# Decoded fields in the edge records, three buffer sets in the sum by source, and layer 1's messages built in PSUM

## The chip, the cores and the metric

The kernel runs on one core of a Trainium2 chip. The core has five engines with instruction streams of their own: TensorE (PE in the profile; its weight loads are PEld), VectorE (DVE), ScalarE (ACT), GpSimd (POOL) and SyncE (SP, which here only issues DMAs). They share the on-chip SBUF; PSUM is the smaller memory that TensorE writes its products into, and DVE and ACT can read and write it too. The metric is the device time of one execution in microseconds (us), as the median of several runs.

## The reference

Four graph layers run one after another on 12500 nodes with 48 features and 400000 edges. The change touches layer 1 and what the layers behind it read. Layer 1 computes a message for each edge and sums the messages by the edge's source node:

```python
src, dst = (edge_index[0], edge_index[1])
gate = jax.nn.silu(edge_attr @ W1.T + b1) @ W2.T + b2
ei = emb[atom_z[src]]
ej = emb[atom_z[dst]]
adapt_logit = jnp.sum(ei * (ej @ adaptW.T), axis=-1, keepdims=True)
gate = gate + adapt_logit
cw = jnp.where(distances < CUTOFF, 0.5 * (jnp.cos(jnp.pi * distances / CUTOFF) + 1.0), 0.0)
mj = node_mult[dst]
msg = gate * h[dst] * (cw * mj)[:, None]
agg = jax.ops.segment_sum(msg, src, num_segments=N)
tot = jax.ops.segment_sum(mj, src, num_segments=N)
agg = agg / jnp.clip(tot, 1e-08, None)[:, None]
```

After it come x = h + agg, a layer norm, and layers 2 (gather by source, sum by destination) and 3 (the same, with one of four relations for each edge).

## The kernel before

The edges come sorted by destination. Partition p of the 128 holds edges p*3125 to p*3125+3124, so an edge column is one edge on each partition. The stages are functions called one after another from `gnn`, each in a block of its own, so a stage ends when its last engine ends. Each engine's instructions run in the order in which they are written; engines meet at semaphores. `Steps` makes each DVE instruction wait for the one before it.

**gather_max** is layer 0. Beside its own work ACT's DMA queue writes zeros over `records_dram` (`clear_records`, 128 pieces) and over other buffers.

**layer1_edges** runs over 130 groups of B = 24 edge columns and a last one of 5. For each group SP loads the attributes, the node rows (`spread`) and the embeddings into one of two sets s. TensorE and ACT compute the gate in three pieces k of SB = 8 columns: four transposes into `tp`, ACT's copy to `attrT`, a product into `hp`, ACT's Silu to `hidden`, and four products into `gp`. `tp`, `hp` and `gp` have two PSUM banks each. DVE (`group`) fills the node rows with 24 steps (L1378), forms `logit` (L1382, L1384) and `coef`, and then waits at L1388 until the scatters of two groups ago have landed. Behind that wait it writes the edge weight and an integer code into the record (L1389, L1390), the slot (L1391), and for each piece adds `logit` to the gate (L1396, out of PSUM), multiplies by the node row (L1400) and by `coef` (L1401) into `message` in SBUF. Last it splits all 24 columns of `message`, 49 values each, into three bf16 parts whose sum is the fp32 value: cast (L1405), subtract (L1407), cast, subtract, cast. POOL then issues 24 scatters (L1347, an indirect DMA each) that put the 128 records of a column at their slots in `records_dram`; the slots stand in order of the source. A record is 76 words: 74 of message parts, the weight and the code. The code packs the source within its block (7 bits), the relation (2), the destination within its block (7), the destination's block (7), and a valid bit at 23.

**sum_messages** reads the records back in 139 batches of Q = 4 groups of 8 x 128 records (`ring`, RS = 2 sets). The order of work in it is set by the loops of each engine:

- SP loads batch g when `summed` and `side_w` tell that batch g-2 is done with the set.
- DVE runs `decode` of batch g+1 and then `place` of batch g. `decode` takes the code apart (L1613 to L1622), writes `r.scode` and `r.kind`, which layers 2 and 3 read, and compares 18 of the 32 columns with iota into one-hot rows (L1623). `place` unpacks the destination and its block (L1631 to L1639), loads the four block offsets into registers (`load_offsets`), looks up where the group goes (L1642, four times), computes the index (L1645 to L1649) and, when `summed` tells that TensorE is done, adds the four sums to `acc` (L1653).
- ACT makes the other 14 one-hot columns (L1569, Abs, then L1575, Relu), and between the two copies the weights into `side` (L1572).
- TensorE sums with 96 products a batch (L1591), the first 48 behind DVE's columns and the rest behind ACT's.
- POOL scatters `side` with four indirect DMAs (L1555) when `side_w` and `side_ready` allow.

**load_side** reads `side` back for layer 2, weights and destination codes apart.

The lines that carry the work of the change, before it:

```python
step(v.tensor_tensor(gate[:, 0:n, :], gate[:, 0:n, :], row[:, s, b:b + n, 0:H], ALU.mult))          # L1400
step(v.tensor_copy(part, message[:, 0:nb, :]))                                                       # L1405
step(v.tensor_tensor(message[:, 0:nb, :], message[:, 0:nb, :], part, ALU.subtract))                  # L1407
```

Of the kernel before, what the change touches and what calls it, by code (L numbers as in the profile page):

```python
# [14 lines left out]
ALU = mybir.AluOpType  # L15
# [7 lines left out]
P = 128  # L23
# [25 lines left out]
SIDE = 17  # L49
W0 = H + EM  # L50
WX = H + 1 + EM
WM = -(-3 * (H + 1) // 2)
WR = WM + 2
# [1161 lines left out]
def layer1_edges(nc, c, sem):  # L1215
# [7 lines left out]
    with ExitStack() as ctx:  # L1223
# [4 lines left out]
        prod, logit, coef, gate = sb("prod", [P, B, EM]), sb("logit", [P, B]), sb("coef", [P, B]), sb("gate", [P, SB, H])  # L1228
        rec, slot = sb("rec", [P, 2, B, WR]), sb("slot", [P, 2, B], I32)
        message = sb("message", [P, B, H + 1])  # L1230
# [5 lines left out]
        ps = lambda n: [ctx.enter_context(nc.psum_tensor(f"e1{n}{s}", [P, 512], F32)) for s in range(2)]  # L1236
        tp, hp, gp_ps = ps("tp"), ps("hp"), ps("gp")
# [41 lines left out]
        def _(pe):  # L1279
# [6 lines left out]
            def group(i, s, nb):  # L1286
                pe.wait_ge(attr_in[s], i * 16 + 16)
                for k in range(-(-nb // SB)):
                    u, q = i * (2 * KB) + (s * KB + k), (s * KB + k) % 2
                    pairs = min(SB // 2, -(-(nb - k * SB) // 2))  # L1290
                    pe.wait_ge(turned_back, u + 1)
                    for m in range(pairs):
                        b = k * SB + 2 * m
                        last = pe.transpose(tp[q][0:2 * A, m * P:(m + 1) * P], attr[:, s, b:b + 2, :].rearrange("p b a -> p (b a)"), r.ident[:, :])  # L1294
                    last.then_inc(turned, 1)
                    pe.wait_ge(turned_back, u + 3)
                    pe.wait_ge(act_done, u + 1)
                    pe.matmul(hp[q][0:2 * H, 0:pairs * P], lhsT=w1[:, :], rhs=attrT[:, q, 0:pairs * P], start=True, stop=True).then_inc(hid, 1)  # L1298
# [12 lines left out]
        def _(act):  # L1311
# [10 lines left out]
            def group(i, s, nb):  # L1322
                for k in range(-(-nb // SB)):
# [4 lines left out]
                    act.activation(attrT[:, q, 0:n], tp[q][0:2 * A, 0:n], ACT.Copy).then_inc(turned_back, 1)  # L1328
                    act.wait_ge(gated, u + 1)
                    act.wait_ge(hid, u + 3)  # L1330
                    act.activation(hidden[0:2 * H, q, 0:n], hp[q][0:2 * H, 0:n], ACT.Silu, bias=b1[:, :]).then_inc(act_done, 1)
# [27 lines left out]
        def _(v):  # L1359
# [8 lines left out]
            step(v.memset(rec[:, :, :, :], 0.0))  # L1368
            v.wait_ge(first_row, 16)

            def group(i, s, nb, first=False):
                g = i * 2 + s
                cols = bass.ds(g * B, nb)
                step(v.tensor_scalar(same[:, s, 0:nb], r.same[:, cols], 1.0, None, ALU.mult))
# [13 lines left out]
                step(v.tensor_scalar(message[:, 0:nb, H], row[:, s, 0:nb, H], 1.0, None, ALU.mult))  # L1388
                step(v.tensor_scalar(rec[:, s, 0:nb, WM], r.w[:, cols], 1.0, None, ALU.mult))  # L1389
                step(v.tensor_scalar(rec[:, s, 0:nb, WM + 1], r.code[:, cols], 1.0, None, ALU.mult))  # L1390
                step(v.tensor_scalar(slot[:, s, 0:nb], r.pos_i[:, cols], 0.0, None, ALU.add))  # L1391
                for k in range(-(-nb // SB)):
                    u, q = i * (2 * KB) + (s * KB + k), (s * KB + k) % 2
                    n, b = min(SB, nb - k * SB), k * SB
                    v.wait_ge(gated, u + 3)
                    ins = v.tensor_tensor(gate[:, 0:n, :], gp_ps[q][:, 0:n * H].rearrange("p (b f) -> p b f", f=H),  # L1396
                                          bc(logit[:, b:b + n].unsqueeze(2), 2, H), ALU.add)
                    step(ins)
                    v.sem_inc(gate_used, 1)  # L1399
                    step(v.tensor_tensor(gate[:, 0:n, :], gate[:, 0:n, :], row[:, s, b:b + n, 0:H], ALU.mult))  # L1400
                    step(v.tensor_tensor(message[:, b:b + n, 0:H], gate[:, 0:n, :], bc(coef[:, b:b + n].unsqueeze(2), 2, H), ALU.mult))  # L1401

                for k in range(3):
                    part = thirds[:, s, 0:nb, k * (H + 1):(k + 1) * (H + 1)]
                    step(v.tensor_copy(part, message[:, 0:nb, :]))  # L1405
                    if k < 2:
                        step(v.tensor_tensor(message[:, 0:nb, :], message[:, 0:nb, :], part, ALU.subtract))  # L1407
# [3 lines left out]
            with v.Fori(1, NI) as i:  # L1411
                step.enter(i - 1, 2 * (1 + B + 3 + 4 + 3 * KB + 5))
# [77 lines left out]
def sum_messages(nc, c, sem, acc):  # L1490
# [6 lines left out]
    RS = 2  # L1497
# [3 lines left out]
    SUM, DELTA = H + 1, NB  # L1501
# [951 lines left out]
```

## Time and profile before

| | us |
|---|---|
| median of 3 runs | 15977.57 |
| lowest and highest | 15970.0, 15980.97 |
| the profiled execution, its own time | 15978.54 |
| its span in the trace | 15976.8 |
| layer1_edges, first to last scatter | 4670.6 to 9026.6 |
| sum_messages, first load issued to its end | 9045.9 to about 10700 |

Over the whole span PE is busy 9867.2 us (62%), DVE 9680.7 (61%), POOL 9446.2 (59%) and ACT 6446.3 (40%). These are averages over stages with different limits, so they say little of any one stage. A row with a pair "busy, mean ns" gives the time in which an instruction of the group ran, and how long one took; what stands behind the bar is the idle time of that engine ahead of them, and who ended it ("issue" means that the engine waited for nothing the profile shows). Idle time of an engine that is not the last to be ready costs nothing.

### The profile page before, as it was taken

To read this page: it belongs to the slowest core of one execution; us is meant where nothing else is said; L and a number is where in the kernel's file an instruction comes from. 1 tells how busy PE (TensorE), PEld (TensorE's weight loads), DVE (VectorE), ACT (ScalarE), POOL (GpSimd) and SP (SyncE) were. 2 spreads that over 40 slices of the span, in tenths; PEclk is the share of its full clock that TensorE was granted. 3 is DMA by queue.
4 is the path that set the end of the run, shared out by engine and by line. 5 is a ranking of instruction groups with operands and counts; after the bars stand their busy time and mean duration, and the time that the engine had idled before them with its cause. 6 is when DMAs were issued, how large, how long until landed. Compare 5 with 4: busy or idle time off the path is not lost. (4 is left out here: it accounts for less than half of the span.)

```text
span 15976.8 us, 341278 instructions
## 1 busy us (share of the span) xinstructions
PE 9867.2 (62%) x102874; PEld 7524.9 (47%) x102877; DVE 9680.7 (61%) x24673; ACT 6446.3 (40%) x12653; POOL 9446.2 (59%) x9803
## 2 busy tenths in 40 slices
PE   4988889999724444444444333328866756667777
PEld 3766666666412222222222233326655645556667
DVE  3222234444246666666666577776766689999996
ACT  1555544444201111111111255535658844456664
POOL 2777777777557777777777544433540024456664
PEclk9999999999855555555555555558985555589998
DMA  3444444444333333333333233323456668843332
GB/s 101 157 152 147 151 143 150 153 147 149 103 84 123 122 123 123 123 123 123 123 123 123 91 108 110 109 80 117 158 148 185 191 202 268 268 138 96 95 96 65
DMA packets 929543, 2153.13 MB, mean 135 GB/s; under 512 B 277077, under 2 KB 294453, under 8 KB 911822
## 3 DMA queue, kind: packets, MB, share of 16 engines
q1 hardware_dynamic: 494774, 1070.80, 22.3%
q0 software_dynamic: 313120, 589.46, 12.0%
q10 hardware_dynamic: 121592, 492.18, 8.5%
q8 instruction: 26, 0.43, 0.0%
q14 instruction: 31, 0.25, 0.0%
HBM read 1066.31 MB, written 1085.40 MB: 135 GB/s over the span
## 5 line engine op out<-in xcount | busy, mean ns | idle before, releaser
L1347 POOL DMA_INDIRECT records_dram<-e1rec,e1slot x3125 | 3403.6, 1089 | 990.0 <-issue 951.1
L652 POOL DMA_INDIRECT g0ring<-rows_dram,g0idx x3125 | 2985.4, 955 | 1232.6 <-issue 934.5
L1302 PE MATMUL e1gp<-e1w,e1hidden 97*128 97x96 f32 x3126 | 786.4, 433 | 2146.3 <-DVEq L1399 1935.4
L906 DVE SCALAR_TENSOR_TENSOR g0state<-g0state,g0flag,g0ring 128x48 f32<-128x48 f32 x3125 | 840.8, 269 | 1950.0 <-DMA g0ring<-rows_dram,g0idx 1868.7
L1302 PEld LDWEIGHTS e1gp<-e1w,e1hidden 97*128 97x128 f32 x3126 | 695.8, 327 | 2777.8 <-issue 2141.4
L2190 DVE TENSOR_SCALAR t3hot<-r_iota,t3small 128x512 bf16<-128x512 bf16 x3892 | 1536.3, 462 | 19.7
L2176 PE MATMUL t3ps<-t3ring,t3hot 128*128 128x144 bf16 x17792 | 1210.8, 227 | 536.1 <-DVE t3hot L2190 536.1
L2129 POOL DMA_INDIRECT granules_dram<-g3rows,g3idx x556 | 540.1, 971 | 1625.3 <-DVE g3idx L2098 1601.1
L2244 POOL TENSOR_TENSOR acc<-acc,t3part 128x192 f32 x1668 | 1102.3, 661 | 641.0 <-ACT t3part L2220 435.0
L2176 PEld LDWEIGHTS t3ps<-t3ring,t3hot 128*128 128x128 bf16 x17792 | 1108.3, 98 | 638.5 <-DVE t3hot L2190 638.4
L1328 ACT ACTIVATE e1attrT<-e1tp 80x512 f32<-80x512 f32 x391 | 231.8, 593 | 2885.5 <-PE e1tp L1294 2885.5
L1555 POOL DMA_INDIRECT side_dram<-s1side,s1didx x556 | 670.2, 1205 | 980.6 <-DVEq L1648 837.0
L1591 PE MATMUL s1ps<-s1ring,s1hot 128*128 128x49 bf16 x13344 | 602.3, 218 | 1045.3 <-DVE s1hot L1623 797.8
L1591 PEld LDWEIGHTS s1ps<-s1ring,s1hot 128*128 128x128 bf16 x13344 | 569.2, 119 | 1079.2 <-issue 813.2
L2054 PE MATMUL g3got<-r_big,g3hot 128*128 x13344 | 730.7, 215 | 495.2 <-DVE g3hot L2071 411.5
L1378 DVE SCALAR_TENSOR_TENSOR e1row<-e1row,e1same,e1spread 128x81 f32<-128x81 f32 x3125 | 958.5, 307 | 126.7 <-DMA e1spread<-spread_dram 9.0
L802 PE MATMUL g0ps<-g0score,g0arena 11*128 11x196 bf16 x3172 | 910.5, 359 | 107.9 <-DMA g0arena<-codes_dram 107.4
L734 ACT ACTIVATE g0arena<-g0ps 128x784 bf16<-128x784 f32 x792 | 653.0, 824 | 802.2 <-PE g0ps L804 706.8
L1298 PE MATMUL e1hp<-e1attrT,e1w 80*96 80x512 f32 (+1 forms) x782 | 790.4, 1114 | 267.1 <-ACT e1attrT L1328 267.1
L1819 POOL DMA_INDIRECT granules_dram<-g2rows,g2idx x556 | 538.2, 968 | 688.3 <-ACT g2rows L1807 466.3
L2054 PEld LDWEIGHTS g3got<-r_big,g3hot 128*128 128x128 bf16 x13344 | 632.8, 116 | 593.0 <-issue 562.2
L1787 DVE TENSOR_SCALAR g2hot<-g2codes,r_part 128x1024 bf16<-128x1024 f32 x556 | 713.2, 1283 | 288.9 <-PE g2codes L1738 277.2
(403 smaller groups left out, 25859.4 us busy)
## 6 DMA issues: line engine op xcount, KB each, us to landing
records_dram<-g0zero ACTq DMA_DIRECT2D x128, 1320.5 KB
s1ring<-records_dram SPq DMA_DIRECT2D x139, 1216.0 KB, 7.1
granules_dram<-e1zero ACTq DMA_DIRECT2D x128, 1251.0 KB, 7.0
t2ring<-granules_dram SPq DMA_DIRECT2D x556, 288.0 KB, 3.0
t3ring<-granules_dram SPq DMA_DIRECT2D x556, 288.0 KB, 2.8
g3codes<-dst_codes_dram SPq DMA_DIRECT2D x556, 256.0 KB
spread_dram<-g0zero ACTq DMA_DIRECT2D x130, 1012.5 KB
e1spread<-spread_dram SPq DMA_DIRECT2D x130, 972.0 KB
```

What stands on the lines that cost most here:

```text
L652: gp.indirect_dma_start(ring[:, s, b, :], None, d.rows0, bass.IndirectOffsetOnAxis(ap=idx[:, s, b:b + 1], axis=0)).then_inc(gathered[s], 16)
L802: pe.matmul(ps[:, o:o + 2 * NB], lhsT=codes[0:11, q, e:e + P], rhs=score[:, 0:2 * NB], start=True, stop=True)
L906: v.scalar_tensor_tensor(state[:, s, b, :], prev, flag[:, s, b:b + 1], ring[:, s, b, 0:H], ALU.min, ALU.max).then_inc(dv, 1)
L1298: pe.matmul(hp[q][0:2 * H, 0:pairs * P], lhsT=w1[:, :], rhs=attrT[:, q, 0:pairs * P], start=True, stop=True).then_inc(hid, 1)
L1302: last = pe.matmul(gp_ps[q][:, m * 2 * H:(m + 1) * 2 * H], lhsT=hidden[:, q, m * P:(m + 1) * P], rhs=w2[:, :], start=True, stop=True)
L1347: gp.indirect_dma_start(d.records, bass.IndirectOffsetOnAxis(ap=slot[:, s, b:b + 1], axis=0), rec[:, s, b, :], None).then_inc(scattered[s] ...
L1378: step(v.scalar_tensor_tensor(row[:, s, b, :], prev, same[:, s, b:b + 1], spread[:, s, b, :], ALU.mult, ALU.add))
L1591: last = pe.matmul(banks[:, q, k, 0:H + 1], lhsT=hot[:, q, k * G + b, :], rhs=parts[:, q, k * G + b, part * (H + 1):(part + 1) * (H + 1)], ...
L2054: last = pe.matmul(got[:, q, b * H:(b + 1) * H], lhsT=hot[:, q, b * P:(b + 1) * P], rhs=r.table_flat[:, bass.ds(off + k * H, H)], start=k ...
L2176: last = pe.matmul(banks[:, q, k // 2, k % 2 * GW:(k % 2 + 1) * GW], lhsT=hot[:, q % 2, b, k * P:(k + 1) * P], rhs=ring[:, q, b, :], start ...
L2190: last = v.tensor_scalar(hot[:, u, b, :], r.iota4[:, :], small[:, u, b:b + 1], None, ALU.is_equal)
L2244: gp.tensor_tensor(to, to, part[:, q % 2, :, :].rearrange("p a (r k f) -> p (a r) k f", r=2, k=3)[:, :, k, :], ALU.add).then_inc(added if ...
```

## The change

The record grows from 76 to 80 words. Instead of the code it carries the weight, the destination + 1, the source + 1, the relation and source in one number (`AT_KIND`), the destination's block, and a 1 (`AT_HELD`), each as a ready fp32 value. DVE takes the code apart in layer1_edges, before the scatter.

In layer1_edges `message` and `gate` give way to `wide`, three PSUM banks: the gate's three operations write and read there, and each piece of 8 columns is split right behind them, in five operations. To make room `tp` and `hp` have one bank each; the waits on them move by one.

In sum_messages there are three sets instead of two. DVE's decoding is gone; the one-hot rows, the lookup and `held` read the ring itself. `r.scode` and `r.kind` are copied by ACT, behind its 14 Abs columns; its copy into `side` takes weight and destination together and stands last. The ring's load waits for `side_ready` as well, and the wait for POOL's earlier scatters (`moved`) moves down in `place`. The four sums share one PSUM bank a set. load_side reads the two fields of `side` interleaved.

```diff
-WR = WM + 2
+AT_W, AT_DST, AT_SRC, AT_KIND, AT_BLOCK, AT_HELD = range(WM, WM + 6)
+WR = WM + 6
...
-                    pe.wait_ge(turned_back, u + 1)
+                    pe.wait_ge(turned_back, u + 2)
...
+                step(v.tensor_scalar(code[:, s, 0:nb], r.code[:, cols], 0.0, None, ALU.add))
...
-                step(v.tensor_scalar(message[:, 0:nb, H], row[:, s, 0:nb, H], 1.0, None, ALU.mult))
-                step(v.tensor_scalar(rec[:, s, 0:nb, WM], r.w[:, cols], 1.0, None, ALU.mult))
-                step(v.tensor_scalar(rec[:, s, 0:nb, WM + 1], r.code[:, cols], 1.0, None, ALU.mult))
+                for k in range(-(-nb // SB)):
+                    n, b = min(SB, nb - k * SB), k * SB
+                    step(v.tensor_scalar(wide[:, k, 0:n, H], row[:, s, b:b + n, H], 1.0, None, ALU.mult))
+                step(v.tensor_scalar(rec[:, s, 0:nb, AT_W], r.w[:, cols], 1.0, None, ALU.mult))
+                for to, shift, mask, one in ((AT_SRC, 0, P - 1, 1.0), (AT_KIND, 0, NR * P - 1, 1.0), (AT_DST, 9, P - 1, 1.0), (AT_BLOCK, 16, P - 1, 0.0)):
+                    if shift:
+                        step(v.tensor_scalar(field[:, 0:nb], code[:, s, 0:nb], shift, None, ALU.arith_shift_right))
+                    step(v.tensor_scalar(field[:, 0:nb], field[:, 0:nb] if shift else code[:, s, 0:nb], mask, None, ALU.bitwise_and))
+                    step(v.tensor_scalar(rec[:, s, 0:nb, to], field[:, 0:nb], one, None, ALU.add))
...
-                for k in range(3):
-                    part = thirds[:, s, 0:nb, k * (H + 1):(k + 1) * (H + 1)]
...
+                    step(v.tensor_tensor(gate, gate, row[:, s, b:b + n, 0:H], ALU.mult))
+                    step(v.tensor_tensor(gate, gate, bc(coef[:, b:b + n].unsqueeze(2), 2, H), ALU.mult))
+                    for part in range(3):
+                        to = thirds[:, s, b:b + n, part * (H + 1):(part + 1) * (H + 1)]
+                        step(v.tensor_copy(to, all_of))
+                        if part < 2:
+                            step(v.tensor_tensor(all_of, all_of, to, ALU.subtract))
...
-    RS = 2
+    RS = SIDE_SETS
...
+                sp.wait_ge(side_ready, g + 1)
...
+                act.activation(r.scode[:, cols], ring[:, q, :, AT_SRC], ACT.Copy)
+                act.activation(r.kind[:, cols], ring[:, q, :, AT_KIND], ACT.Copy)
...
+                v.tensor_tensor(hot[:, q, 0:NV, :], bc(r.iota1[:, :].unsqueeze(1), 1, NV), bc(ring[:, q, 0:NV, AT_SRC:AT_SRC + 1], 2, P),
+                                ALU.is_equal).then_inc(hot_v, 1)
```

**DVE in layer1_edges, the end of a group's work.** The names: `e1message` is `message` before and the PSUM banks `wide` after, `e1gp` the gate's product, `e1rec` the record. Before:

```order
L1396 TENSOR_TENSOR e1gate<-e1gp,e1logit 128x384
L1400 TENSOR_TENSOR e1gate<-e1gate,e1row 128x384
L1401 TENSOR_TENSOR e1message<-e1gate,e1coef 128x8x48
L1405 CAST e1rec<-e1message 128x24x49
L1407 TENSOR_TENSOR e1message<-e1message,e1rec 128x1176
L1405 CAST e1rec<-e1message 128x24x49
```

After:

```order
L1409 TENSOR_TENSOR e1message<-e1gp,e1logit 128x8x48
L1412 TENSOR_TENSOR e1message<-e1message,e1row 128x8x48
L1413 TENSOR_TENSOR e1message<-e1message,e1coef 128x8x48
L1416 CAST e1rec<-e1message 128x8x49
L1418 TENSOR_TENSOR e1message<-e1message,e1rec 128x392
L1416 CAST e1rec<-e1message 128x8x49
```

The split of all 24 columns has become a split of 8, three times a group, each behind its own gate.

**DVE in layer1_edges, behind the wait for the scatters.** `e1slot` is the slot of each record, `e1code` the integer code, `e1field` a scratch. Before:

```order
L1388 TENSOR_SCALAR e1message<-e1row 128x24
L1389 TENSOR_SCALAR e1rec<-r_w 128x24
L1390 TENSOR_SCALAR e1rec<-r_code 128x24
L1391 TENSOR_SCALAR e1slot<-r_pos 128x24
L1396 TENSOR_TENSOR e1gate<-e1gp,e1logit 128x384
```

After, from the write of the third field on:

```order
L1402 TENSOR_SCALAR e1rec<-e1field 128x24
L1400 TENSOR_SCALAR e1field<-e1code 128x24
L1401 TENSOR_SCALAR e1field<-e1field 128x24
L1402 TENSOR_SCALAR e1rec<-e1field 128x24
L1403 TENSOR_SCALAR e1slot<-r_pos 128x24
L1409 TENSOR_TENSOR e1message<-e1gp,e1logit 128x8x48
```

Ten such small steps stand between the weight and the slot, where one stood.

**DVE in sum_messages, from the one-hot rows to the lookup.** `s1hot` are the one-hot rows, `s1scratch` and `s1at` the lookup's outputs, `TENSOR_LOAD` loads the block offsets. Before:

```order
L1622 SCALAR_TENSOR_TENSOR r_kind<-s1part_i,s1who 128x32
L1623 TENSOR_TENSOR s1hot<-r_iota,s1who 128x2304
L1631 TENSOR_SCALAR s1part_i<-s1code_i 128x32
L1632 TENSOR_SCALAR s1part_i<-s1part_i 128x32
L1633 TENSOR_SCALAR s1part_i<-s1code_i 128x4
L1634 TENSOR_SCALAR s1part_i<-s1part_i 128x4
L1635 CAST s1at<-s1part_i 128x4
L1637 TENSOR_TENSOR s1side<-s1part_i,s1valid 128x4x8
L1639 TENSOR_SCALAR s1side<-s1rank 128x4
L1477 TENSOR_LOAD r_src_sum
L1642 ISA
L1642 SCALAR_TENSOR_TENSOR s1scratch,s1at<-r_iota,s1at,r_big 128x98
```

After:

```order
L1650 TENSOR_TENSOR acc<-acc,s1ps 128x49
L1627 TENSOR_TENSOR s1hot<-r_iota,s1ring 128x2304
L1488 TENSOR_LOAD r_src_sum
L1637 ISA
L1637 SCALAR_TENSOR_TENSOR s1scratch,s1at<-r_iota,s1ring,r_big 128x98
```

The additions of the batch before are followed at once by the one-hot rows, and these by the offsets and the lookup.

## Rows read from the trace of the kernel before

**Rows 1.** Stages layer1_edges, sum_messages: us; busy (count) PE, PEld, DVE, ACT, POOL; PEclk; DMA share.
```profile
4670.00:9027.00 4357.00, 1889.81 (x5411) 1076.29 (x5411) 2665.05 (x5955) 655.06 (x900) 3403.60 (x3125) 0.50 0.36 120
9045.00:10700.00 1655.00, 602.31 (x13344) 569.22 (x13344) 1152.33 (x4452) 839.14 (x2224) 671.96 (x559) 0.50 0.38 111
```

**Rows 2.** Costliest groups: busy, mean ns | idle before, releaser.
```profile
L1347 POOL DMA_INDIRECT records_dram<-e1rec,e1slot x3125 | 3403.6, 1089 | 990.0 <-issue 951.1
...
L1302 PE MATMUL e1gp<-e1w,e1hidden 97*128 97x96 f32 x3126 | 786.4, 433 | 2146.3 <-DVEq L1399 1935.4
```

**Rows 3.** Line L1347, the scatters: shortest, median, longest; who waited for them.
```profile
L1347 POOL DMA_INDIRECT records_dram<-e1rec,e1slot x3125: 965/969/1929, 4670.6 to 9025.6; - x196
...
  DVE e1message L1388: 1239.7, 129
```

**Rows 4.** Timeline of layer1_edges: start, us, engine, line, operation [idle before].
```profile
7015.57 0.56 DVE L1396 TENSOR_TENSOR e1gate<-e1gp,e1logit 128x384 f32<-128x384 f32 x1
7015.77 0.98 POOL L1347 DMA_INDIRECT records_dram<-e1rec,e1slot  x1 [0.30 <-issue]
...
7016.87 0.56 DVE L1401 TENSOR_TENSOR e1message<-e1gate,e1coef 128x384 f32<-128x384 f32 x1
7017.05 1.22 POOL L1347 DMA_INDIRECT records_dram<-e1rec,e1slot  x1 [0.30 <-issue]
...
7021.43 0.78 DVE L1405 CAST e1rec<-e1message 128x1176 bf16<-128x1176 f32 x1
...
7022.24 1.38 DVE L1407 TENSOR_TENSOR e1message<-e1message,e1rec 128x1176 f32<-128x1176 f32 x1
7022.63 1.92 POOL L1347 DMA_INDIRECT records_dram<-e1rec,e1slot  x1 [0.30 <-issue]
...
7025.88 0.77 DVE L1405 CAST e1rec<-e1message 128x1176 bf16<-128x1176 f32 x1
...
7048.23 0.22 DVE L1389 TENSOR_SCALAR e1rec<-r_w 128x24 f32 x1
7048.23 0.97 POOL L1347 DMA_INDIRECT records_dram<-e1rec,e1slot  x1 [0.30 <-issue]
```

**Rows 5.** Groups by line: one in PSUM, a copy out of it.
```profile
L2081 DVE TENSOR_TENSOR g3got<-g3got,g3rows 128x384 f32<-128x384 f32 x556 | 310.8, 559 | 47.4 <-ACT g3rows L2115 44.3
...
L398 DVE COPY rows<-zps 128x224 f32<-128x224 f32 x14 | 5.5, 392 | 39.1 <-PE zps L426 39.1
```

**Rows 6.** Timeline of one batch of sum_messages, DVE and ACT.
```profile
9512.64 0.19 DVE L1613 TENSOR_SCALAR s1code_i<-s1ring 128x32 int32<-128x32 f32 x1 [0.65 <-DVE acc L1653]
...
9513.78 4.20 ACT L1569 ACTIVATE s1hot<-r_iota,s1who 128x128 bf16<-128x128 f32 x14 [4.36 <-DVE s1who L1617]
...
9515.07 2.56 DVE L1623 TENSOR_TENSOR s1hot<-r_iota,s1who 128x2304 bf16<-128x2304 f32 x1
9517.54 0.17 DVE L1631 TENSOR_SCALAR s1part_i<-s1code_i 128x32 int32<-128x32 int32 x1
...
9519.69 1.68 ACT L1575 ACTIVATE s1hot<-s1hot 128x1792 bf16<-128x1792 bf16 x1
9519.89 0.32 DVE L1642 SCALAR_TENSOR_TENSOR s1scratch<-r_iota,s1at,r_big 128x98 f32<-128x98 f32 x1 [0.70 <-DVE s1side L1639]
...
9521.76 0.16 DVE L1645 TENSOR_TENSOR s1at<-s1at,s1home 128x4 f32<-128x4 f32 x1
...
9522.94 1.22 DVE L1653 TENSOR_TENSOR acc<-acc,s1ps 128x49 f32 x4 [0.23 <-DVE r_didx L1649]
...
9524.41 0.25 DVE L1613 TENSOR_SCALAR s1code_i<-s1ring 128x32 int32<-128x32 f32 x1 [0.25 <-DVE acc L1653]
```

**Rows 7.** L1623, L1555: shortest, median, longest; first, last start. Last: L1537's ring loads.
```profile
L1623 DVE TENSOR_TENSOR s1hot<-r_iota,s1who x139: 2557/2557/2560, 9064.7 to 10678.4; 128x2304 bf16<-128x2304 f32 x139
...
L1555 POOL DMA_INDIRECT side_dram<-s1side,s1didx x556: 963/969/2933, 9076.6 to 10697.0; - x186
...
DMA to landing us min/median/max: 6.0/7.1/16.9
```

More of the change, by code:

```diff
@@ L1564, in finish @@
             def finish(i, q, g):
+                cols = bass.ds(g * NT, NT)
                 act.wait_ge(landed[q], i * 16 + 16)
-                act.wait_ge(ready, g + 1)
                 act.wait_ge(summed, g + 1)
-                for k in range(HA):
-                    last = act.activation(hot[:, q, NV + k, :], r.iota1[:, :], ACT.Abs, bias=who[:, q, NV + k:NV + k + 1], scale=-1.0)
+                for k in range(NV, NT):
+                    last = act.activation(hot[:, q, k, :], r.iota1[:, :], ACT.Abs, bias=ring[:, q, k, AT_SRC:AT_SRC + 1], scale=-1.0)
                 last.then_inc(abs_done, 1)
-                wait_again(act, moved[q], i, 16 * Q)
-                act.activation(side[:, q, :, 0:G].rearrange("p g b -> p g b"), ring[:, q, :, WM].rearrange("p (g b) -> p g b", b=G), ACT.Copy).then_inc(side_w, 1)
+                act.activation(r.scode[:, cols], ring[:, q, :, AT_SRC], ACT.Copy)
+                act.activation(r.kind[:, cols], ring[:, q, :, AT_KIND], ACT.Copy)
                 act.wait_ge(abs_done, g + 1)
@@ L1590, in products @@
                         for part in range(3):
[L1591 removed]
+                            last = pe.matmul(banks[:, q, k * P:k * P + SUM], lhsT=hot[:, q, k * G + b, :], rhs=parts[:, q, k * G + b, part * SUM:(part + 1) * SUM],
                                              start=b == 0 and part == 0, stop=b == G - 1 and part == 2)
@@ L1636, in place @@
-                wait_again(v, moved[q], i, 16 * Q)
-                step(v.tensor_tensor(side[:, q, :, G:2 * G], part_i[:, 2, :].rearrange("p (g b) -> p g b", b=G),
-                                     valid[:, q, :].rearrange("p (g b) -> p g b", b=G), ALU.add))
-                step(v.tensor_scalar(side[:, q, :, 2 * G], rank[:, groups], 1.0, None, ALU.add))
+                held = ring[:, q, :, AT_HELD].rearrange("p (g b) -> p g b", b=G)[:, :, 0]
                 offs = load_offsets(nc, v, r.src_sum, g * Q, Q, (NB - 1) * SUM)
@@ L1648, in place @@
+                step(v.tensor_tensor(at[:, 0, :], at[:, 0, :], home[:, groups], ALU.add))
+                step(v.tensor_tensor(at[:, 1, :], at[:, 0, :], held, ALU.mult))
+                wait_again(v, moved[q], i, 16 * Q)
+                step(v.tensor_scalar(side[:, q, :, 2 * G], rank[:, groups], 1.0, None, ALU.add))
+                step(v.tensor_tensor(didx[:, q, :], at[:, 1, :], spare[:, q * Q:(q + 1) * Q], ALU.add))
                 v.sem_inc(side_ready, 1)
@@ L1668, in _ @@
             step.leave(TURNS // RS - 1)
-            place(TURNS // RS, 0, TURNS // RS * RS)
+            for q in range(TURNS % RS):
+                assert q == 0
+                place(TURNS // RS, q, TURNS // RS * RS + q)
 def thirds_of(v, step, table, x, tmp):
```

102 lines of the change are left out of this document (42 added, 60 removed).

## The prediction

> **What bounds the kernel now.** The stages follow one another on one core, so I read the busy time by stage first [rows 1]. The diff touches two. In layer1_edges, 4357 us, POOL is busy 3404 us of them and DVE 2665. In sum_messages, 1655 us, no engine is busy all the time; DVE has the most, 1152 us. TensorE sits at a granted clock of 0.50 in both (1.2 GHz) and is busy 43% and 36%, so it bounds neither.
>
> In layer1_edges one group of 24 edge columns issues 24 scatters on POOL. POOL is idle 990 us around the 3125 scatters, 951 of them "issue": 0.30 us between two scatters in which it waits for nothing [rows 2]. So POOL never stops, and DVE waits for it: L1388 was held 1239.7 us in 129 cases, 9.6 us a group, by scatters that had not landed [rows 3]. The stage is 130.2 groups of 33.45 us (first to last scatter 4355 us).
>
> The scatter has a floor: median 969 ns, mean 1089, maximum 1929 [rows 2, 3]. The timeline of one group shows who makes it long [rows 4]. The scatter at 7022.63 took 1.92 us; it began inside the 1.38 us subtraction L1407, which ended at 7023.62, and took 0.93 us from there. The one at 7017.05 (1.22) began inside L1401. All the long ones begin inside a DVE operation with two SBUF operands (L1407, L1400, L1401, L1382). A cast that runs beside a scatter, 7021.43 to 7022.21, adds at most 0.1 us. This group has five such scatters in its second half, 0.25, 0.12, 0.10, 0.95 and 0.95 us over the floor, two of which stand in the rows: 2.4 us to L1400, L1401 and L1407, and 0.15 more to L1378 and L1382. The next group repeats it with 2.4 and 0.8. The means give the same sum: (1089-969) ns x 24 = 2.9 us a group.
>
> In sum_messages the 139 batches follow at 11.69 us (L1623 from 9064.7 to 10678.4, 138 intervals) [rows 7]. The timeline of one batch is a DVE chain without a real wait: each idle time is named after DVE's own last instruction, and only the hot-row comparison L1623 is long [rows 6]. So DVE's instruction count sets this stage, by number more than by size.
>
> **Part 1, layer 1's messages in PSUM (layer1_edges).** *POOL.* L1400, L1401 and the split's subtraction read a PSUM operand and one SBUF operand after the change. L1396 already does so, and the scatter at 7015.77 that began inside it took 0.98 [rows 4]. So the 2.4 us go, and a group is 24 x (0.969+0.303) = 30.5 us plus 0.5 for L1378 and L1382, which stay: **31.1 us**.
> *DVE.* Its work per group is 33.45 less the 9.6 it waited = 23.9 us. Added:
> - The split: it was 1176 elements at a time, from 7021.43 to 7026.65, 5.2 us [rows 4]. It becomes per 8 columns three casts and two subtractions of 392 elements. A copy out of PSUM of 224 elements takes 392 ns and a subtraction in PSUM of 384 takes 559 [rows 5]. The first is 224/0.96+159, so 392 elements are 567 ns; the second scales to 566. With 0.035 us between two steps (the cast at 7021.43 and L1407 [rows 4]): 15 x 0.60 = 9.0 us, so +3.8.
> - The fields: ten small operations for the one that wrote the code, each like L1389 (0.2 us [rows 4]) and 0.035 to the next, 2.35 us, less the write saved, plus one read of the code in front, about equal: +2.3. The count column goes out in three pieces instead of one, two more of the kind: +0.45.
>
> That is 23.9+3.8+2.3+0.45 = **30.5 us**, just under POOL's 31.1. The nearest rows carry no figure for a chain of dependent steps through PSUM; if its 24 steps each cost up to 60 ns more, DVE is at 31.9. From below, nothing makes DVE set a period under POOL's 31.1. I take 31.2, since two engines within 2% disturb each other: (33.45-31.2) x 130 = **-290 us**, with ends -200 and -330.
> The single tp and hp banks cost nothing: TensorE already waits for ACT's copy before the product that reads it, and it was idle 1935 us for DVE's release of the gate banks (L1399) [rows 2], 15 us of each group, so its chain is 18.6 us of 31. The records grow from 304 to 320 bytes; the stage's DMA share is 0.36 [rows 1].
>
> The Trainium skill's page VectorE: DVE Perf Modes (Why PSUM operands drop a tier) speaks against this part: an fp32 cast from PSUM loses the two-element rate. The table in its section The TRN2 errata puts such a cast at 120+392 cycles of 0.96 GHz, an estimate of 533 ns. By that price the nine casts are 0.3 us a group cheaper than by the row's 567, and POOL bounds all the same.
>
> **Part 2, no decoding in sum_messages.** Of the batch in [rows 6] these go: the eight steps from 9512.64 to 9515.07 (2.43 us); the six from 9517.54 on, and the 0.70 us ahead of L1642 in which the block offsets are loaded, together 9517.54 to 9519.89 (2.35 us). The offset load now stands right behind L1623, which no longer has a waited step after it, and hides under its 2.56 us. The rank write moves between L1646 and L1647, +0.34 with its address. What stays: 2.47 (L1623) + 1.87 (9519.89 to 9521.76) + 1.18 (to 9522.94) + 0.34 + 1.67 (four additions at 9522.94, 1.22, and the turn, 0.25 to 0.65) = **7.5 us**. If the offset load isn't hidden, 8.2.
> Who is late next? ACT: 14 Abs 4.2 us, Relu 1.68 [rows 6], side copy 0.3, the two new copies 0.3 each, and turns: 7.0. POOL: four scatters, 5.1, and up to 2.3 when one begins inside L1623 (in the row at most 2933 ns [rows 7]): 7.4. TensorE 4.5. The ring: a load landed in 7.1 us median, 6.0 to 16.9 [rows 7], for 5% less data. A set is now held from its load until side_ready: 7.5 + L1623 + a place + L1623 + 2.8 = 20.7 us over three sets = 6.9. All stay under 7.5, but three are near. I take 7.7: (11.69-7.7) x 138 = **-550 us**, ends -350 (9.1 us, a ring or ACT bound) and -580.
>
> **Part 3, the rest.** Clearing the records in gather_max moves 5% more, some 9 MB, beside a busy TensorE: +5, an estimate, ends 0 and +51 (all of it exposed at the ring load's 1216 KB in 7.1 us). load_side reads every second element in two copies, a few us at most.
>
> Sum against the profiled 15978.5 us (span 15976.8 and 1.7 around it; the median is 1.0 below): 15978.5-290-550+5-1 = **15143 us**.
>
> **The rivals.**
> A. *DVE becomes the bound of layer1_edges.* It needs only 0.6 us more than my sum. At 33 us a group the gain is 60: 15370. For it: 68 steps a group instead of 46, and dependent PSUM traffic. Against: layer 3 subtracts in PSUM at the normal rate [rows 5].
> B. *The contention stays.* If PSUM operations hold POOL too, POOL keeps its 33.4: 15430. Against: the scatter inside L1396.
> C. *sum_messages finds another bound at about 9.1 us*, the ring load or ACT: -350 there, 15340.
> D. *The change's small operations hold POOL.* The ten field steps work SBUF to SBUF. The scatter that began with L1389 at 7048.23 took 0.97 [rows 4]; if each of the ten held POOL for its 0.2 us, the period is up to 33: 15370. The Trainium skill's page SBUF — State Buffer (Who interferes with whom) says so: a VectorE operation in a two-port mode keeps GpSimd from writing descriptors. The trace disagrees so far, with its cast that cost 0.1 us.
> E. *Slower.* Every step that writes or reads PSUM costs a round trip before the next may start. DVE passes today's 33.45 us at +0.12 us on each of the 24 steps, and eats part 2's gain too once a group is 33.45+550/130 = 37.7, that is +0.30 us a step: at +0.35, 38.9 us, +710-550+4 = 16140. Against: L1396 reads PSUM and starts the next step as the others do.
> F. *It doesn't do what it says*, the order of sum_messages is kept by waits I missed: part 1 alone, 15690.
>
> **How the numbers follow.** Forecast 0.66; A 0.11; B 0.05; C 0.10; D 0.03; E 0.02; F 0.02; within 0.2% of before 0.01. The likeliest range is 15080 to 15240. For 8 in 10 it must reach to C and A: low 15060 (-330 and -580), high 15370. A measurement tells 0.2% from no change. Faster is everything but E and the last: 0.97; same 0.01, slower 0.02.
>
> **What would show it.** In layer1_edges: a mean scatter near 0.99 us instead of 1.089, none of 1.9 us, the long ones only in L1382's successor; DVE's wait for scatters shrunk from 9.6 to about 0.6 us a group, while POOL's idle stays "issue". If POOL waits for DVE (DVEq) instead, A. In sum_messages: the comparison every 7.6 us, the 0.65 us gap for the offsets gone. If DVE waits for the ring's DMA, C. The prediction is wrong if DMAs slow one another in the ring loads, now 1280 KB every 7.7 us instead of 1216 every 11.7, or if PSUM steps cost more than their SBUF twins.

## Result and profile after

The changed kernel takes **15033.3 us** (median of 4 runs, 15031.3 to 15038.3) against 15976.2 for the kernel before, measured beside it: a ratio of 0.9411, interval 0.9394 to 0.9427. That is 943 us less. The forecast was 15143 us (15060 to 15370): the direction and both places are right, but the kernel is 110 us faster than forecast and 27 us below the range.

The same two stages as in [rows 1], by window of the trace: us; busy (count) of PE, PEld, DVE, ACT, POOL; granted clock; DMA share; GB/s.

```profile
4670.00:8672.00 4002.00, 1888.09 (x5411) 1076.05 (x5411) 3447.13 (x8811) 654.35 (x900) 3044.00 (x3125) 0.50 0.38 132
8690.00:9764.00 1074.00, 556.98 (x13344) 545.75 (x13344) 764.65 (x2506) 864.07 (x2502) 721.82 (x559) 0.64 0.59 179
```

layer1_edges fell from 4357 to 4002 us, with DVE now the busier engine (3447 us where it had 2665) and POOL's busy time down from 3404 to 3044. sum_messages fell from 1655 to 1074 us. From a stage's first to its last instruction the changes are -354.3 and -589.1 us, together all of the 943; every other stage stayed within 3 us.

The page's groups that answer to [rows 2], then the scatters of layer1_edges by source line, which answer to [rows 3] (shortest, median, longest ns; first and last start; what they waited for; who waited for them):

```profile
L1351 POOL DMA_INDIRECT records_dram<-e1rec,e1slot x3125 | 3044.0, 974 | 995.4 <-issue 932.0
...
L1306 PE MATMUL e1gp<-e1w,e1hidden 97*128 97x96 f32 x3126 | 785.8, 433 | 1807.1 <-DVEq L1411 1592.3
```

```profile
L1351 POOL DMA_INDIRECT records_dram<-e1rec,e1slot x3125: 965/969/1477, 4675.4 to 8670.6; - x196
its engine sat idle before it (us, times) until:
  issue: 932.0, 3058
  DVEq L1419: 63.1, 66
...
who waited for it (us, times):
  DVE e1message L1396: 0.2, 1
```

The mean scatter is 974 ns where it was 1089. DVE's wait for scatters went from 1239.7 us to 0.2. Of the 66 pauses of POOL that the view puts down to DVE, one of 43.2 us is the stage's start; the other 65 are 0.305 us each, exactly the pause that stands between any two scatters (932.0/3058 now, 951.1/3120 before). So neither engine waits for the other. A group takes (8670.6-4675.4)/130.2 = 30.69 us, and POOL fills it: 24 x (0.974+0.305) = 30.69. With every scatter at the median of 0.969 it would need 30.57. Which of the two sets the period, this trace alone can't tell; experiments 4 and 5 show that **DVE is the bound, by 0.12 us a group**.

The timeline at six places (start, us, engine, line, operation, idle before it) answers to [rows 4]:

```profile
6511.94 0.57 DVE L1416 CAST e1rec<-e1message 128x392 bf16<-128x392 f32 x1
6512.37 0.96 POOL L1351 DMA_INDIRECT records_dram<-e1rec,e1slot  x1 [0.30 <-issue]
...
6514.36 0.57 DVE L1416 CAST e1rec<-e1message 128x392 bf16<-128x392 f32 x1
...
6517.45 0.97 POOL L1351 DMA_INDIRECT records_dram<-e1rec,e1slot  x1 [0.30 <-issue]
...
6523.87 1.03 POOL L1351 DMA_INDIRECT records_dram<-e1rec,e1slot  x1 [0.30 <-issue]
6524.21 0.96 DVE L1388 TENSOR_TENSOR e1prod<-e1emb,e1row 128x768 f32<-128x768 f32 x1 [0.15 <-DVE e1row L1384]
...
6525.21 0.97 POOL L1351 DMA_INDIRECT records_dram<-e1rec,e1slot  x1 [0.30 <-issue]
...
6527.76 0.97 POOL L1351 DMA_INDIRECT records_dram<-e1rec,e1slot  x1 [0.30 <-issue]
6527.77 0.20 DVE L1402 TENSOR_SCALAR e1rec<-e1field 128x24 f32<-128x24 int32 x1
...
6661.97 0.57 DVE L1418 TENSOR_TENSOR e1message<-e1message,e1rec 128x392 f32<-128x392 f32 x1
...
6662.00 0.97 POOL L1351 DMA_INDIRECT records_dram<-e1rec,e1slot  x1 [0.30 <-issue]
...
6689.75 0.57 DVE L1412 TENSOR_TENSOR e1message<-e1message,e1row 128x384 f32<-128x384 f32 x1
6690.24 0.97 POOL L1351 DMA_INDIRECT records_dram<-e1rec,e1slot  x1 [0.30 <-issue]
```

A scatter that begins inside a cast (6512.37), with a field step (6527.76), inside a subtraction (6662.00) or inside the multiplication L1412 (6690.24) takes its 0.97 us. Over the whole stage 202 scatters begin inside the subtraction, none takes over 0.98 us; 324 begin inside L1412, none over 0.98. Two kinds of DVE operation with two SBUF operands are left: the 24 short fills L1384 (L1378 before) and the product L1388 (L1382 before). The 900 scatters that begin inside a fill are 19 ns longer on average, 0.13 us a group, which is about all that is left of the 2.9. The product lies between the starts of two scatters, at 6523.87 and 6525.21, and stays there: in all but two of the groups from the third on it begins 0.33 to 0.42 us after a scatter's start. The 38 scatters that still begin inside it, nearly all at its end, cost 0.004 us a group; before it was 128, and 0.44 us. The two engines run in step: the last cast of a group ends at 6514.93 and POOL starts that group's scatters at 6517.45, and this distance lies between 2.5 and 2.8 us in every group from the third to the last. It would be 0.9 us if POOL waited for the cast, as at the stage's start.

In sum_messages the comparison (L1623 before, L1627 now) answers to [rows 7], by source line:

```profile
L1627 DVE TENSOR_TENSOR s1hot<-r_iota,s1ring x139: 2557/2559/2632, 8708.3 to 9745.3; 128x2304 bf16<-128x2304 f32 x139
its engine sat idle before it (us, times) until:
  DVE acc L1650: 50.9, 128
  DMA s1ring<-records_dram: 11.9, 2
  PE s1ps L1606: 6.4, 9
```

A batch takes (9745.3-8708.3)/138 = 7.51 us where it took 11.69. DVE waits in earnest only twice for the ring. One batch in the timeline (DVE alone) answers to [rows 6]:

```profile
9201.09 2.56 DVE L1627 TENSOR_TENSOR s1hot<-r_iota,s1ring 128x2304 bf16<-128x2304 f32 x1 [0.33 <-DVE acc L1650]
...
9203.56 0.32 DVE L1637 SCALAR_TENSOR_TENSOR s1scratch<-r_iota,s1ring,r_big 128x98 f32<-128x98 f32 x1
...
9206.92 1.23 DVE L1650 TENSOR_TENSOR acc<-acc,s1ps 128x49 f32 x4 [0.23 <-DVE r_didx L1646]
...
9208.85 2.56 DVE L1627 TENSOR_TENSOR s1hot<-r_iota,s1ring 128x2304 bf16<-128x2304 f32 x1 [0.71 <-DVE acc L1650]
```

L1637 starts before the comparison's recorded end (9203.65): the offset load ahead of it, which used to show as 0.70 us idle, is hidden.

### The profile page after: what moved, and what is told of

The parts are those of the page before. It is cut to its first block and busy times, and to the rows that moved or that the text cites. A ratio compares the mean times of both kernels' runs of the same rounds, so it can differ in the third digit from the quotient of the medians.

```text
span 15029.7 us, 342826 instructions
## 1 busy us (share of the span) xinstructions
PE 9816.7 (65%) x102876; PEld 7494.9 (50%) x102877; DVE 10076.5 (67%) x25598; ACT 6461.3 (43%) x12931; POOL 9137.3 (61%) x9803
## 5 line engine op out<-in xcount | busy, mean ns | idle before, releaser
L1351 POOL DMA_INDIRECT records_dram<-e1rec,e1slot x3125 | 3044.0, 974 | 995.4 <-issue 932.0
L1384 DVE SCALAR_TENSOR_TENSOR e1row<-e1row,e1same,e1spread 128x81 f32<-128x81 f32 x3125 | 958.7, 307 | 125.9 <-DMA e1spread<-spread_dram 8.3
L1567 POOL DMA_INDIRECT side_dram<-s1side,s1didx x556 | 720.4, 1296 | 349.2 <-issue 322.5
L1606 PE MATMUL s1ps<-s1ring,s1hot 128*128 128x49 bf16 x13344 | 557.0, 215 | 509.1 <-DVE s1hot L1627 498.7
L743 ACT ACTIVATE g0arena<-g0ps 128x392 bf16<-128x392 f32 x784 | 389.7, 497 | 1161.9 <-PE g0ps L848 1161.9
```

Source lines behind the costliest of these rows:

```text
L1351: gp.indirect_dma_start(d.records, bass.IndirectOffsetOnAxis(ap=slot[:, s, b:b + 1], axis=0), rec[:, s, b, :], None).then_inc(scattered[s] ...
L1384: step(v.scalar_tensor_tensor(row[:, s, b, :], prev, same[:, s, b:b + 1], spread[:, s, b, :], ALU.mult, ALU.add))
L1567: gp.indirect_dma_start(d.side, bass.IndirectOffsetOnAxis(ap=didx[:, q, k:k + 1], axis=0), side[:, q, k, :], None).then_inc(moved[q], 16)
```

## Experiments

Ten variants ran, each beside the kernel before (15974 to 15983 us in those batches); its ratio to that has its interval. The period is that of a group of layer1_edges (first to last scatter over 130.2), the last column sum_messages from first to last instruction.

| variant | us | ratio (interval) | group, us | mean scatter, ns | sum_messages |
|---|---|---|---|---|---|
| before | 15976 | 1 | 33.45 | 1089 | 1663.0 |
| changed | 15033 | 0.941 (0.939-0.943) | 30.69 | 974 | 1073.9 |
| part 1 alone | 15631 | 0.978 (0.975-0.981) | 30.90 | 983 | 1655.4 |
| part 1 alone, 2 idle steps | 15742 | 0.985 (0.982-0.988) | 31.49 | 982 | 1655.6 |
| changed, messages in SBUF as before | 15302 | 0.958 (0.955-0.960) | 32.82 | 1063 | 1074.3 |
| changed, only `wide` in SBUF | 15227 | 0.953 (0.950-0.956) | 32.19 | 1036 | 1073.9 |
| changed, 2 idle steps | 15087 | 0.944 (0.941-0.947) | 31.16 | 993 | 1073.2 |
| changed, 2 sets | 15649 | 0.979 (0.976-0.982) | - | - | 1671.7 |
| before, 3 sets | 15943 | 0.998 (0.997-0.999) | - | - | 1630.0 |
| changed, NV = 16 | 14997 | 0.939 (0.936-0.941) | - | - | 1043.0 |
| changed, shift and mask at once | 15042 | 0.942 (0.940-0.943) | 30.77 | 977 | 1071.9 |
| both of these | 15007 | 0.940 (0.938-0.941) | - | 979 | 1036.0 |

**1. The two parts apart.** The kernel before with part 1 of the change and nothing else: layer 1's messages in PSUM, the split by pieces, `tp` and `hp` with one bank each. From its edit:

```diff
+        banks = ctx.enter_context(nc.psum_tensor("e1message", [P, KB, 512], F32))
+        wide = banks[:, :, 0:SB * (H + 1)].rearrange("p k (b f) -> p k b f", f=H + 1)
...
-                    step(v.tensor_tensor(gate[:, 0:n, :], gate[:, 0:n, :], row[:, s, b:b + n, 0:H], ALU.mult))
+                    step(v.tensor_tensor(gate, gate, row[:, s, b:b + n, 0:H], ALU.mult))
```

> Part 1 alone: layer1_edges with messages built and split in PSUM by pieces of 8 columns, but the old record of 76 words with the integer code, and the old sum_messages. Common ground: the scatters no longer meet two-SBUF-operand subtractions, DVE has about 28.2 us of work a group, so POOL sets the pace and DVE waits for landed scatters again. Theory 1 (as predicted: one two-operand multiply L1382 and the fill steps go on costing 0.5 us a group): 31.1 us a group, mean scatter 0.990 us, 15976-305 = 15670 us. Theory 2 (what L1382 costs depends on where in the scatters' rhythm it falls, and can vanish as it did in the changed kernel): 30.6 us a group, mean scatter 0.972 us, 15605 us. Rival (PSUM gives little by itself): above 15850.

Measured 15631 us, -345, between the two theories (why it isn't the lower one: experiment 4); the changed kernel is 598 faster still, nearly all of it sum_messages (1655.4 to 1073.9). And the changed kernel with the messages back in SBUF and the split of all 24 columns at once, as before (`gate` shares the memory of `prod`). From its edit:

```diff
-        banks = ctx.enter_context(nc.psum_tensor("e1message", [P, KB, 512], F32))
-        wide = banks[:, :, 0:SB * (H + 1)].rearrange("p k (b f) -> p k b f", f=H + 1)
+        message = sb("message", [P, B, H + 1])
```

> Part 2 alone: the changed kernel with message and gate back in SBUF and the split of all 24 columns at once, as before (gate shares the memory of prod, which is idle then, since SBUF has no room left). Fields, three sets and the new sum_messages stay. Theory (port): the scatters are as long as before, mean 1.09 us, 33.4 us a group, layer1_edges gives nothing; sum_messages 1074 us as in the changed kernel; 15033+354 = about 15390 us. Rival (the record's 320 bytes or the split of DVE's work make the scatters short): near 15033 us.

Measured 15302, 88 under the expected. This kernel's sum_messages is the changed one's (1074.3), so that part is independent of the other. But its layer1_edges, to which the field steps add work on an engine that had 9.6 us to spare, became *faster* than before (32.82 us a group instead of 33.45), with the same operations on two SBUF operands:

```profile
L1351 POOL DMA_INDIRECT records_dram<-e1rec,e1slot x3125 | 3321.2, 1063 | 991.4 <-issue 913.5
```

The mean scatter is 1063 ns instead of 1089. Nothing that holds scatters was removed, so the steps' place against the scatters' starts decides how many are caught, and how much of an operation is still to come when they are.

**2. Is it the operands in PSUM?** One line of the changed kernel; all steps and their order stay:

```diff
-        banks = ctx.enter_context(nc.psum_tensor("e1message", [P, KB, 512], F32))
+        banks = sb("message", [P, KB, SB * (H + 1)])
```

> The changed kernel with one difference: wide, where the gate is weighted and the message is split, lies in SBUF instead of PSUM; every step, its size and its order stay. Theory (a scatter that begins inside a DVE operation with two SBUF operands waits for its end): twelve such operations of 0.57 us a group, each costing about 0.57*0.57/2/1.27 = 0.13 us, and L1388 on top: mean scatter about 1.04 us, 32.0 to 32.6 us a group, bound by POOL, although DVE's casts get shorter (0.37 instead of 0.57 us): 15200 to 15280 us. Rival (the size of the pieces made the difference, not the place of the operand): 30.6 us a group, 15030 us.

Measured 15227 us, inside the expected range. The casts got shorter (0.37 us instead of 0.57), so DVE had less to do, and the group still grew to 32.19 us. Scatters by source line, and a piece of the timeline:

```profile
L1351 POOL DMA_INDIRECT records_dram<-e1rec,e1slot x3125: 966/972/1354, 4679.6 to 8869.8; - x196
...
who waited for it (us, times):
  DVE e1message L1396: 421.8, 122
```

```profile
6502.91 0.57 DVE L1418 TENSOR_TENSOR e1message<-e1message,e1rec 128x392 f32<-128x392 f32 x1
6503.01 1.30 POOL L1351 DMA_INDIRECT records_dram<-e1rec,e1slot  x1 [0.30 <-issue]
...
6504.51 0.37 DVE L1416 CAST e1rec<-e1message 128x392 bf16<-128x392 f32 x1
6504.62 1.09 POOL L1351 DMA_INDIRECT records_dram<-e1rec,e1slot  x1 [0.30 <-issue]
```

The scatter that begins 0.10 us into the subtraction takes 1.30 us. The one that began 0.03 us into the same subtraction in the changed kernel, at 6662.00, took 0.97. With all steps in place, the operands in PSUM are worth 1.50 us a group, 194 us of the kernel.

They are not all of part 1's gain. With every operand in SBUF this variant still has 32.19 us a group where the kernel before had 33.45, 161 us less in the stage. The scatters that begin inside a subtraction cost 1.88 us a group when it took 1176 elements at a time, and 0.80 here with 392: so some of that gain is the split by pieces, and some can be phase, as in the variant before; no run separates the two. And a cast from SBUF to SBUF holds scatters too, though less: 408 begin inside one and are 0.11 us longer on average, 0.34 us a group. Of the 635 that begin inside a cast out of PSUM in the changed kernel none takes over 0.98 us.

**3. Why three sets?** The changed kernel with two sets, and the kernel before with three:

```diff
-SIDE_SETS = 3
+SIDE_SETS = 2
```

> The changed kernel with two buffer sets in sum_messages instead of three. Theory (a set is held from its load until side_ready, 20.7 us worked out before: load 7.5, two one-hot comparisons, a place and most of the next): two sets give 10.4 us a batch, 139 x 2.9 = +400 us, 15430 us, and DVE waits for the ring's DMA. Rival (only the decoding mattered, DVE bounds with two sets as well): 7.5 us a batch, 15033 us.

```diff
-    RS = 2
+    RS = 3
...
-        banks = ctx.enter_context(nc.psum_tensor("s1ps", [P, RS, Q, 512], F32))
+        banks = ctx.enter_context(nc.psum_tensor("s1ps", [P, RS, 512], F32))
```

> The kernel before with nothing changed but three buffer sets in sum_messages (its four sums share one PSUM bank a set, to make them fit); the decoding stays. Theory (DVE's chain of 11.7 us a batch bounds, as the rows of before say): no change, 1655 us for the stage, 15975 us. Rival (the third set alone brings the gain, since two sets without decoding were as slow as before): 7.5 to 10 us a batch, 15400 to 15740 us.

The third set alone gave -35 us where none was expected, 33 of them in the stage, and two sets gave 15649 us, 220 more than expected: **without the third set, taking the decoding out gains nothing** (1671.7 us for the stage, 1663.0 before), in the form that it has here, where the ring itself is read and its load waits for `side_ready` as well. Together they gave -589. The comparison with two sets, and the waits (who waited, for whom, us, times, longest):

```profile
L1627 DVE TENSOR_TENSOR s1hot<-r_iota,s1ring x139: 2557/2558/2560, 8732.7 to 10359.9; 128x2304 bf16<-128x2304 f32 x139
```

```profile
ACT s1hot L1581 <- DMA s1ring<-records_dram: 861.6, 138, 92.5
DVE s1hot L1627 <- DMA s1ring<-records_dram: 664.4, 139, 11.4
```

```profile
9499.89 0.16 DVE L1644 TENSOR_TENSOR s1didx<-s1at,s1spare 128x4 int32<-128x4 f32 x1
...
9500.35 23.61 SPq L1548 DMA_DIRECT2D s1ring<-records_dram  x3
...
9500.73 0.24 ACT L1589 ACTIVATE s1side<-s1ring 128x64 f32<-128x64 f32 x1
...
9506.34 2.56 DVE L1627 TENSOR_TENSOR s1hot<-r_iota,s1ring 128x2304 bf16<-128x2304 f32 x1 [4.43 <-DMA s1ring<-records_dram]
...
9511.37 0.16 DVE L1644 TENSOR_TENSOR s1didx<-s1at,s1spare 128x4 int32<-128x4 f32 x1
```

The last fence is its timeline; SP's row merges three loads, of which the first is issued at 9500.35. The load into a set waits for that set's side rows and their index. DVE finishes them with L1644, after the *next* batch's comparison, and that waits for the next batch's load. The load at 9500.35 comes 0.30 us after the end of L1644 and ahead of ACT's copy at 9500.73, so it is DVE that it waited for. From the end of L1644, 9500.05, to load landed and comparison begun at 9506.34 is 6.3 us, then to the end of the next L1644, 9511.53, 5.2: 11.5 us around one loop. The comparisons follow at (10359.9-8732.7)/138 = 11.8. With RS sets RS-1 batches go by in one such loop, so three sets give about 11.8/2 = 5.9, under DVE's 7.5.

**4. How near are the two engines?** Two idle DVE steps of 8 elements ahead of the product, some 0.42 us a group, in the kernel with part 1 alone and in the changed one:

```diff
+                for _ in range(2):
+                    step(v.tensor_scalar(pad[:, 0:8], pad[:, 8:16], 1.0, None, ALU.mult))
```

> Part 1 alone with two idle 8-element steps (0.2 us each) put ahead of L1382's product in each group. DVE waits for POOL there, so its own work has room for them; only the place of the product in the scatters' rhythm of 1.27 us moves, by 0.4 us. Theory (the cost of the product is a matter of that place): the mean scatter moves from 0.983 us to another value between 0.972 and 1.00, the time by up to +50 or -35 us against 15631. Rival (the product costs what it costs, on average): mean scatter 0.983 us, within 5 us of 15631.

> The changed kernel with the same two idle steps, 0.4 us of DVE work a group. Theory (DVE bounds layer1_edges now, at 30.7 us a group, with POOL waiting for it): 130 x 0.4 = +52 us, 15085 us, and POOL waits for DVE more. Rival (POOL's 24 scatters bound it): no change, 15033 us, or what the moved product costs.

The changed kernel gave 15087 us, as expected. The expected waits of POOL did not come:

```profile
L1352 POOL DMA_INDIRECT records_dram<-e1rec,e1slot x3125: 965/969/1712, 4677.5 to 8733.4; - x196
...
  DVEq L1423: 45.1, 3
```

```profile
6524.84 0.96 DVE L1392 TENSOR_TENSOR e1prod<-e1emb,e1row 128x768 f32<-128x768 f32 x1
6524.94 1.71 POOL L1352 DMA_INDIRECT records_dram<-e1rec,e1slot  x1 [0.30 <-issue]
```

POOL's 45.1 us are the stage's start, but for 1.3. DVE waits for no scatter and for no other engine: its chain is longer by the two steps and the gaps behind them, 0.47 us, and so is the group (31.16 us instead of 30.69). POOL, which would need 30.57, follows. The product has moved onto a scatter's start (6524.94, 1.71 us, the second fence, a timeline), the mean scatter is 19 ns longer, and 24 x (0.993+0.305) = 31.15 us fills DVE's group again. So **DVE sets the period, and POOL is held to it by collisions, not by waits**. I read it so: POOL, the faster, gains on DVE until its scatters catch enough of DVE's operations to lose what it is ahead. That this keeps the two in step is argued from these figures, and no run was made for it.

Part 1 alone took 111 us more with the same two steps, and its mean scatter didn't move (983, 982), so neither of the two expectations held. The waits of DVE in that stage, first of part 1 alone, then with the two steps:

```profile
DVE e1same L1375 <- issue: 270.5, 63, 4.6
DVE e1row L1379 <- issue: 103.1, 63, 2.3
```

```profile
DVE e1same L1377 <- issue: 410.8, 63, 6.9
```

Both have a stall of some 6 us at the top of the loop, once in each turn of two groups (63 times), for which the profile names no releaser. The changed kernel has none there. With it part 1's DVE needs about 28.0+2.9 = 30.9 us a group, which is its period, and 31.5 with the steps' 0.4 and a stall grown to 3.1 a group. That gives 78 us of the 111; 31 of the rest stand in layer2_sum, which the edit doesn't touch (890 us instead of 859).

The pages say more of the stall. Of the DMA queues that carry instructions, one row (packets, MB, share), the same in both variants of part 1, and then that of the changed kernel:

```profile
q14 instruction: 347, 2.84, 0.1%
```

```profile
q14 instruction: 33, 0.26, 0.0%
```

All other kernels here have 31 to 33. In layer1_edges 320 such packets move in each of the two variants and 3 to 5 in every other kernel: five more in each of the 63 turns, one of them 1.2 us after DVE falls idle in most. So instructions are loaded again in each turn of the loop, and the stall goes with it. No run varied the loading by itself, so the cause is argued. The 31 us in layer2_sum are not of this kind (2 packets there in both) and stay open.

**5. Can it be better?** Three variants of the changed kernel: fewer one-hot columns on DVE in sum_messages, more on ACT (NV); shift and mask in one operation, two steps a group fewer in layer1_edges; both.

```diff
-    NV = 18
+    NV = 16
```

> The changed kernel with 16 of the 32 one-hot columns on DVE and 16 on ACT, where it was 18 and 14. Theory (DVE's own work bounds sum_messages at 7.51 us a batch, ACT has 1.3 us to spare): DVE loses 256 elements, 0.27 us a batch, ACT gains two Abs and a longer Relu, 0.8 us; 139 x 0.27 = 37 us less, 14996 us. Rival (POOL's scatters or the ring bound as well): no change, 15033 us.

```diff
-                        step(v.tensor_scalar(field[:, 0:nb], code[:, s, 0:nb], shift, None, ALU.arith_shift_right))
-                    step(v.tensor_scalar(field[:, 0:nb], field[:, 0:nb] if shift else code[:, s, 0:nb], mask, None, ALU.bitwise_and))
+                        step(v.tensor_scalar(field[:, 0:nb], code[:, s, 0:nb], shift, mask, ALU.arith_shift_right, ALU.bitwise_and))
+                    else:
+                        step(v.tensor_scalar(field[:, 0:nb], code[:, s, 0:nb], mask, None, ALU.bitwise_and))
```

> The changed kernel with the shift and the mask of each field done by one tensor_scalar with two operations instead of two steps: two VectorE steps a group fewer in layer1_edges (0.18 us and a gap of 0.03 each, 0.43 us a group), so VectorE's own work falls from 30.69 to about 30.26 us a group. Theory (VectorE bounded the changed kernel by 0.1 us only; GpSimd's 24 scatters of 0.974 us with issues of 0.30 us, 30.6 us, are the floor behind it): GpSimd becomes the bound, and the gain is at most 0.1 us x 130 = 12 us; the phase between the engines moves, so the long product may fall on a scatter's start again, which cost 0.25 to 0.45 us a group in other runs: 15020 to 15080 us. Rival (VectorE is the bound and GpSimd has room): -0.43 x 130 = -55 us, 14978 us.

> The run with shift and mask at once, and with 16 instead of its present number of one-hot columns on VectorE in sum_messages, which alone gave -36 us against the changed kernel (14997 us). The two touch different stages, so the gains should add: the time of the shift-and-mask run less 36 us, with sum_messages at 1043 us. Rival (a wait or a stall at a loop's turn moves with the program's length, as it seems to in the run of part 1 with two idle steps): the sum differs by more than 15 us.

NV = 16 gave **14997 us**, the best of all: the comparison went from 2.56 to 2.29 us, and the stage from 1073.9 to 1043.0. Less DVE work in layer1_edges gained nothing (15042, 4 runs between 15031 and 15045, no different from the changed kernel). There DVE waits for scatters again:

```profile
L1351 POOL DMA_INDIRECT records_dram<-e1rec,e1slot x3125 | 3054.4, 977 | 995.3 <-issue 947.2
```

```profile
  DVE e1message L1396: 87.3, 46
```

Here POOL bounds, with 24 x (0.977+0.305) = 30.77 us, the measured period. So POOL stands right behind DVE, at 30.57 us and what collisions add; only a change that shortens both could go further. Both edits together gave 15007, the one's time less 35.

## Why the prediction was wrong, step by step

- **What bounded the kernel:** right. POOL, its scatters lengthened by DVE operations on two SBUF operands, bounded layer1_edges; a DVE chain bounded sum_messages.
- **The 2.4 us of L1400, L1401 and L1407 go:** right (no scatter that begins inside their successors takes over 0.98 us; experiment 2).
- **"plus 0.5 for L1378 and L1382, which stay":** wrong, and it is the step that failed. It read the collisions of the two groups in the trace as a property of the operation. They are one of phase: the same product cost 0.44 us a group before, 0.24 in part 1 alone, 0.48 in the changed kernel with two idle steps, and 0.004 in the changed kernel. Now (974-969) ns x 24 = 0.12 us is left, so the term was 0.38 us, 50 us in all, too large. The range kept it as well: its end of -330 is 30.9 us a group.
- **DVE's 30.5 us:** right (30.69). Its terms held: a cast out of PSUM takes 568 ns (567 worked out), a subtraction 574 (566), a field step 0.18 to 0.26 us. By the table in the Trainium skill's VectorE: DVE Perf Modes (The TRN2 errata) the cast is estimated at 533 ns; the measured 568 decides.
- **"I take 31.2, since two engines within 2% disturb each other":** wrong in size. The opposite occurred: with no scatter to wait for, they ran in step. (31.2-30.69) x 130 = 66 us, of which 50 are the term above. I also put POOL first; it was DVE, so rival A's mechanism came true at a period at which it costs nothing, and without its sign, POOL waiting for DVE.
- **sum_messages, the sum of 7.5:** right; 7.51. **"I take 7.7"** added 0.2 for three near neighbours. None reached DVE: 26 us. Another 12 lie in the stage's ends, where the shorter chain counts once more.
- **The ring, "20.7 us over three sets = 6.9":** the formula is wrong, though its verdict held. For two sets it says 10.4 where 11.8 was measured (experiment 3).
- **Part 3, +5:** about 0; layer1_edges begins at 4630.5 us instead of 4631.2.
- **The range's fast end, 15060:** its end of -330 for layer1_edges was narrower than the argument's own floor, 33.45-30.5 = 2.95 us x 130 = -384; the measured -354 lay between. Its end of -580 for sum_messages was that part's floor, 4.2 x 138, and the measured -589 passed it by the stage's ends. The 66, 39 and 5 us above are the 110 that the forecast missed.
- **Rivals:** B and D are out (mean scatter 974; field steps hold nothing). C's bound did not come; experiment 3 shows that one set fewer brings it, and further than C had it. E is out: one PSUM step follows another after 34 ns, as in SBUF. F is out.

## What to carry to other kernels

A VectorE operation with two SBUF operands lengthens a GpSimd scatter that starts inside it by about what is left of it, so moving one operand to PSUM can be worth more than the DVE time that it costs while the scatters bound. When you sum such collisions from a trace, take their cost as a range from none to all: any edit moves the phase. Before you call a short pause a wait, compare it with the pause that the engine always makes: here 65 "waits" of 0.305 us were no waits, and the engine that looked held was full. And before you count what fewer instructions in a software pipeline give, write down the loop through the buffers and divide it by the batches that really fit in it: with S sets and a look-ahead of one that is S-1, and here the gain needed the third set and the shorter chain together.

## What the runs showed of the hardware

- How long a scatter is held depends on its start. A product begun at 6524.84 with a scatter at 6524.94 made that 1.71 us; the same product begun 0.34 us after a scatter's start (6524.21 and 6523.87) left it at 1.03. The Trainium skill's SBUF — State Buffer (Who interferes with whom) says that a VectorE instruction with two SBUF inputs contends with a GpSimd instruction that reads SBUF; the runs agree, with 1.30 us in SBUF and 0.97 in PSUM for a subtraction. It also says that a two-port cast shuts GpSimd out for its whole length. The scatter that began 0.11 us into a cast of 0.37 us took 1.09, so it cost 0.12 us, not the 0.26 us that were left of the cast; the measurement decides.
- Two engines can run at one period with no wait between them. Two DVE steps more lengthened the group by 0.47 us, their own time, and the scatters grew from 974 to 993 ns to fill it; two fewer left POOL as the bound, at 977 ns.
- A stall of some 6 us in each turn of a loop, in the two variants that moved 320 packets of instructions in that stage, and in no other, where it was 3 to 5; and 31 us in a stage that the edit doesn't touch. A difference of 0.2 to 0.5% between two variants can come from such a thing, and only the trace tells.
- In sum_messages the granted clock rose from 0.50, the 1.2 GHz level, to a mean of 0.64, while TensorE's busy share rose from 36% to 52%. TensorE was waiting for DVE's comparison in both.
